# Two graph layers over one adjacency matrix: the first sweep by block columns, tile pieces stationary

**Profiler page.** The page is one execution under the profiler, slowest core; times in us unless marked ns, Lnnn a source line. Parts: engine busy times, 40 slices in busy tenths (PEclk is TensorE's granted clock), DMA queues, the critical chain, the costliest instruction groups (busy, mean ns, idle before and its releaser), DMA issues.

```text
span 1813.5 us, 16886 instructions
## 1 busy us (share of the span) xinstructions
PE 1640.0 (90%) x6136; PEld 1116.5 (62%) x6136; DVE 1206.5 (67%) x1550; ACT 754.2 (42%) x904; POOL 167.5 (9%) x177
## 2 busy tenths in 40 slices
PE   0247789999999999977999999999999999999996
PEld 0123344444444444436788888888888878888885
DVE  1444556767767854636776666466465999999996
ACT  5554332220000000014554545444444777777774
POOL 0000000000000000012110000000000011111111
PEclk9778899999999999988999999999999999999998
DMA  9999999998987769326777665666565999999991
GB/s 384 421 421 421 421 421 401 389 399 357 403 362 310 277 244 383 122 102 220 267 257 271 260 234 208 239 248 232 208 235 225 422 419 420 398 388 387 395 397 77
DMA packets 85906, 573.38 MB, mean 316 GB/s; under 512 B 10400, under 2 KB 10656, under 8 KB 20288
## 3 DMA queue, kind: packets, MB, share of 16 engines
q1 hardware_dynamic: 76320, 541.23, 74.9%
q0 software_dynamic: 9504, 31.07, 4.7%
HBM read 556.79 MB, written 15.47 MB: 316 GB/s over the span
## 4 chain that ended last, share of the span: by engine, by line
PE 77%; DMA 11%; DVE 8%; issue 2%; ACT 1%; POOL 1%; SPq 1%; ACTq 0%; DVEq 0%
PE acc L677 29%; PE acc L701 15%; PE acc L703 15%; PE acc L702 15%; DMA lent<-adj_tiles 7%; DVE low L820 3%; DMA own<-adj_tiles 2%; DMA own<-adj_far 1%; DMA lent<-adj_far 1%; DVE run L831 1%; PE turned L613 1%; ACT high L720 1%; DVE stats L798 1%; PE mixed L644 1%; PE acc L691 1%
## 5 line engine op out<-in xcount | busy, mean ns | idle before, releaser
L701 PE MATMUL acc<-high,feat_high 128*128 128x512 f32 x1336 | 529.8, 397 | 17.6 <-DVE feat_low L912 9.4
L677 PE MATMUL acc<-lent,feat 128*128 128x512 f32 x1168 | 525.5, 610 | 20.3 <-DVE feat L868 14.5
L703 PE MATMUL acc<-high,feat_low 128*128 128x512 f32 x1336 | 523.1, 392 | 0.0
L702 PE MATMUL acc<-low,feat_high 128*128 128x512 f32 x1336 | 522.6, 391 | 0.0
L820 DVE TENSOR_TENSOR low<-own,high 128x1024 fp32r<-128x1024 f32 x330 | 390.4, 1220 | 152.2 <-ACT high L720 150.8
L720 ACT CAST high<-own 128x1024 fp32r<-128x1024 f32 x330 | 338.3, 1054 | 212.8 <-PE acc L703 198.0
L677 PEld LDWEIGHTS acc<-lent,feat 128*128 128x128 f32 x1168 | 227.3, 196 | 305.6 <-issue 289.2
L831 DVE TENSOR_TENSOR run<-run,lent 128x2048 f32<-128x2048 f32 x135 | 309.4, 2292 | 133.9 <-DMA lent<-adj_tiles 128.4
L701 PEld LDWEIGHTS acc<-high,feat_high 128*128 128x128 f32 x1336 | 252.4, 189 | 71.7 <-issue 11.2
L703 PEld LDWEIGHTS acc<-high,feat_low 128*128 128x128 f32 x1336 | 252.2, 189 | 54.0
L702 PEld LDWEIGHTS acc<-low,feat_high 128*128 128x128 f32 x1336 | 252.7, 189 | 50.6
(11 more groups left out here) (69 smaller groups left out, 674.4 us busy)
## 6 DMA issues: line engine op xcount, KB each, us to landing
lent<-adj_tiles SPq DMA_DIRECT2D x237, 1024.0 KB, 11.9
own<-adj_tiles SPq DMA_DIRECT2D x197, 1024.0 KB, 6.7
lent<-adj_far SPq DMA_DIRECT2D x60, 1024.0 KB, 23.0
own<-adj_far SPq DMA_DIRECT2D x18, 1024.0 KB, 23.7
x_in<-x_rows POOLq DMA_DIRECT2D x32, 256.0 KB, 6.4
sums_rows<-stage POOLq DMA_DIRECT2D x27, 256.0 KB, 6.3
sums_in<-sums_rows POOLq DMA_DIRECT2D x27, 256.0 KB, 8.9
x_t<-x_cols SPq DMA_DIRECT2D x16, 256.0 KB, 15.6
```

The costliest lines, as they stand in the source:

```text
L677: mm = nc.tensor.matmul(bank, feat0[:, j * Q + q, :], raw(n)[:, q * T:(q + 1) * T], start=(u == plan.first[g] and q == 0), stop=(u == plan ...
L701: nc.tensor.matmul(bank, f_high, a_high[:, chunk], start=(u == plan.first[g] and q == 0), stop=False)
L702: nc.tensor.matmul(bank, f_high, a_low[:, chunk], start=False, stop=False)
L703: mm = nc.tensor.matmul(bank, f_low, a_high[:, chunk], start=False, stop=(u == plan.last[g] and q == Q - 1))
```

**Timings so far.**

| what | value |
| --- | --- |
| time, median of 3 runs | 1814.25 us (1811.89 to 1814.79) |
| the profiled execution's own time | 1815.33 us |
| its span in the trace | 1813.5 us |
| TensorE matmul (PE) busy | 1640.0 us, 90% of the span |
| TensorE weight loads (PEld) busy | 1116.5 us, 62% |
| VectorE (DVE) busy | 1206.5 us, 67% |
| ScalarE (ACT) busy | 754.2 us, 42% |
| GpSimd (POOL) busy | 167.5 us, 9% |
| DMA | 573.38 MB, mean 316 GB/s |
| mean granted TensorE clock | 0.966 of full speed |

**Computes.**

```python
fc = x @ W0 + b0                                  # layer 0
d = jnp.sum(adj, axis=1)
s = 1.0 / (jnp.sqrt(d) + 1e-8)
x = layernorm(x + (adj * s[:, None] * s[None, :]) @ fc)

hat = adj + jnp.eye(8192)                         # layer 1
t = 1.0 / jnp.sqrt(jnp.sum(hat, axis=1))
y = (hat * t[:, None] * t[None, :]) @ (x @ W1) + b1
x = layernorm(x + jax.nn.relu(y))
```

**Patch.** Sweep 1 goes by block columns. Phase r loads row r from the diagonal to the right (near and far tiles) mixed with the panel of column r-1, which is all tiles of that column below the diagonal. When a column's features are ready, TensorE takes its near tiles and its panel. The pieces (128x128) of a tile are now stationary, and what is moved is 128 features beside a column of ones, 129 columns; so the sums of a row's left part come out of the same matmuls, and VectorE adds only the tiles from the diagonal to the right. Each half of a tile gets a PSUM bank of its own, which VectorE copies or adds ("flush") to sums in SBUF; these have rows on the partitions and need no transposing. The sums of nine rows go through DRAM. Far columns are listed one by one in the layout of the far tiles, so that the number of near tiles can differ by column: 3 for columns up to 11, then 2, 2, 2 and 6. Sweeps 2 and 3 keep their matmuls.

```diff
-NEAR = [3] * NB
+NEAR = [3] * 12 + [2, 2, 2, 6]
-LENT1_SLOTS = 16
+H_SLOTS, LENT1_SLOTS = 4, 14
+W = P + 1
+SPILLED, NAT_AT = 9, 7
+PANEL_TAIL = 3
+FOLDED, SCALED, NEAR_EVERY, FLUSH_LAG = 2.0, 4.0, 1.2, 0.6
...
+def phase(r):
+    near = [(1, r, j) for j in range(r, NB) if early(r, j)]
+    far = [(0, r, t) for t in range(far_width(r) // T)]
+    panel = [(1, i, r - 1) for i in range(r, NB)] if r else []
+    half = len(far) // 2
+    row = far[:half] + near + far[half:]
+    if not panel:
+        return row
+    kept = min(PANEL_TAIL, len(panel) - 1)
+    middle = panel[:len(panel) - kept]
+    spread = sorted([((k + 0.5) / len(row), 1, e) for k, e in enumerate(row)] +
+                    [((k + 0.5) / len(middle) if k else 0.3 / len(row), 0, e) for k, e in enumerate(middle)])
+    return [e for _, _, e in spread] + panel[len(panel) - kept:]
...
+        ready = [end + SCALED for end in self.row_end]
+        steps = []
+        for j in range(NB):
+            steps.append((self.row_end[j] + FOLDED, 0, "row", j, j))
+            for k in range(held(j) + 1):
+                steps.append((ready[j] + NEAR_EVERY * k, 1, "near", j - k, j))
+            for i in range(j + 1, NB):
+                steps.append((max(number[(1, i, j)] + 0.5, ready[j]), 2, "panel", i, j))
...
+                if u < plan.natives:
+                    pe.wait_ge(feat0_ready, j + 1)
+                    pe.wait_ge(tile_landed[plan.slot[n]], 16 * plan.landings[n])
+                    for half in range(2):
+                        v = 2 * u + half
+                        bank = acc[v % BANKS]
+                        if v >= BANKS:
+                            pe.wait_ge(visit_flushed, v - BANKS + 1)
+                        for c in range(HQ):
+                            rows = slice((half * HQ + c) * P, (half * HQ + c + 1) * P)
+                            for q in range(Q):
+                                mm = nc.tensor.matmul(bank[:, c * W:(c + 1) * W], raw(n)[:, q * T:(q + 1) * T][:, rows],
+                                                      feat0[:, j * Q + q, :], start=(q == 0), stop=(q == Q - 1))
+                        mm.then_inc(halves_used, 1)
+                    continue
...
-                    for q in range(Q):
-                        mm = nc.tensor.matmul(bank, feat0[:, j * Q + q, :], raw(n)[:, q * T:(q + 1) * T],
-                                              start=(u == plan.first[g] and q == 0),
-                                              stop=(u == plan.last[g] and q == Q - 1))
...
+                elif kind == "flush":
+                    _, r, j, _ = takes[i]
+                    before = [u for u in plan.row_takes[r] if u < i]
+                    for half in range(2):
+                        v = 2 * i + half
+                        summed = acc[v % BANKS][:, :HQ * W].rearrange("p (c f) -> p c f", c=HQ)
+                        part = nat(r)[:, half * HQ:(half + 1) * HQ, :]
+                        dve.wait_ge(halves_used, v + 1)
+                        if before:
+                            dve.wait_ge(visit_flushed, 2 * before[-1] + half + 1)
+                            ins = nc.vector.tensor_tensor(part, part, summed, ALU.add)
+                        else:
+                            ins = nc.vector.tensor_copy(part, summed)
+                        ins.then_inc(visit_flushed, 1)
...
+                    if i > 0:
+                        dve.wait_ge(visit_flushed, 2 * plan.left_takes[i][-1] + 2)
+                        then(nc.vector.tensor_tensor(far[:, :], far[:, :], nat(i)[:, :, P], ALU.add))
...
+                    nc.vector.memset(feat0[:, i * Q:(i + 1) * Q, P:W], 1.0)
...
+                elif kind == "prepare":
...
+                    for q in range(Q):
+                        ins = nc.vector.scalar_tensor_tensor(
+                            out=x_in[:, r, q, :], in0=early_sums[:, q, :P], scalar=scale[:, i, 0, q:q + 1],
+                            in1=x_in[:, r, q, :], op0=ALU.mult, op1=ALU.add)
+                    ins.then_inc(prepared, 1)
```

More of the change, by code:

```diff
@@ L42, in early, with far_columns @@
     return i + held(j) >= j
+def far_columns(i):
+    return [j for j in range(i, NB) if not early(i, j)]
 def far_width(i):
-    return T * len([j for j in range(i, NB) if not early(i, j)])
+    return T * len(far_columns(i))
 def far_pieces(i, t):
@@ L85, in __init__ @@
     def __init__(self):
-        self.loads = [e for i in range(NB) for e in row_order(i)]
+        self.loads, self.row_end, self.phase_start = [], [], []
+        for r in range(NB):
+            self.phase_start.append(len(self.loads))
+            self.loads += phase(r)
+            needed = [n for n, (sweep, i, j) in enumerate(self.loads) if i == r]
+            self.row_end.append(max(needed))
         self.loads += [(2, i, j) for i in reversed(range(NB - 1)) for j in reversed(range(i + 1, NB))]
@@ L90, in __init__ @@
         self.takes, self.pe_before, self.degree_at = [], {}, []
-        needs, order = [], []
-        def take(sweep, i, j, layers, scaled=False):
-            n = number[(sweep, i, j)]
[L97 to L117, removed]
+        ready = [end + SCALED for end in self.row_end]
@@ new lines, in __init__ @@
+        steps = []
[5 more added lines that the diff above has]
+                steps.append((max(number[(1, i, j)] + 0.5, ready[j]), 2, "panel", i, j))
+        needs, order = [], []
+        reached = 0
+        for place, _, kind, i, j in sorted(steps):
+            reached = max(reached, place)
+            if kind == "row":
+                self.pe_before.setdefault(len(self.takes), []).extend([("features0", j), ("degree", j)])
+                self.degree_at.append(len(self.takes))
+                continue
+            needs.append(min(-int(-reached // 1), NB * NB - 1))
+            order.append(reached)
+            self.takes.append((number[(1, i, j)], i, j, (0,)))
@@ L118, in __init__ @@
+        self.natives = len(self.takes)
+        for sweep, i, j in self.loads[NB * NB:]:
+            n = number[(sweep, i, j)]
+            needs.append(max(n, needs[-1]))
+            order.append(max(n, order[-1]))
+            self.takes.append((n, i, j, (0, 1) if sweep == 2 and not early(i, j) else (1,)))
         self.end = len(self.takes)
         self.needs = needs
+        self.row_takes = {i: [u for u in range(self.natives) if self.takes[u][1] == i] for i in range(NB)}
+        self.left_takes = {i: [u for u in self.row_takes[i] if self.takes[u][2] < i] for i in range(NB)}
@@ L122, in __init__ @@
+        for i in range(SPILLED):
+            assert max(self.takes[u][2] for u in self.row_takes[i]) < i + NAT_AT
         self.group = []
@@ L126, in __init__ @@
             for layer in layers:
[L127 to L130, removed]
+                if u >= self.natives:
+                    kind = "late0" if layer == 0 else ("right1" if j > i else "left1")
+                    g = of[layer] = (kind, i)
+                    first.setdefault(g, u)
+                    self.last[g] = u
             self.group.append(of)
@@ L142, in __init__ @@
         for i in reversed(range(NB)):
-            end = self.last[("late0", i) if i in self.late_rows else ("early0", i)]
+            end = self.last[("late0", i)] if i in self.late_rows else self.row_takes[i][-1]
             need = feature_needed[i]
@@ L176, in __init__ @@
             used[b] += 1
+        self.visits_before = [max(v for v in range(2 * self.natives) if v % BANKS == b) + 1 for b in range(BANKS)]
         lo_order = []
         for u, (n, i, j, layers) in enumerate(self.takes):
-            key = (order[u] + SPLIT_LAG, 0.3)
+            key = (order[u] + (FLUSH_LAG if u < self.natives else SPLIT_LAG), 0.3)
             lo_order.append(max(key, lo_order[-1] if lo_order else key))
@@ L187, in __init__ @@
         self.lent_again = last_late0
-        self.natives = len([u for u in self.takes if self.loads[u[0]][0] == 1])
         holds = [None] * (OWN_SLOTS + LENT1_SLOTS + LENT3_SLOTS)
@@ L204, in free_at, with short @@
                 return needs[self.take_of[m]]
-            s = min(usable, key=lambda s: (free_at(s), s))
-            assert free_at(s) < n, (n, s, free_at(s))
+            def short(s):
+                return s < OWN_SLOTS or s - OWN_SLOTS in SHORT_HELD
+            fit = [s for s in usable if free_at(s) < n]
+            assert fit, (n, self.loads[n], [free_at(s) for s in usable])
+            lasting = sweep == 1 and j >= i and j >= LASTING
+            s = min(fit, key=lambda s: (lasting and short(s), free_at(s), s))
             self.slot.append(s)
@@ L210, in __init__, with last_on @@
             holds[s] = n
+        def last_on(slots):
+            return max([u for u in range(self.natives) if self.slot[self.takes[u][0]] - OWN_SLOTS in slots])
+        self.feature_clear = {}
+        for i in range(NB):
+            over = [H_SLOTS + (o - NAT_BYTES) // (TILE * 4) for o in (i * T * 4, NB * T * 4 + i * T * 4) if o >= NAT_BYTES]
```

(133 more changed lines are left out.)

166 lines of the change are left out of this document (80 added, 86 removed).

**Predicted.** Sweep 1 was taken as bound by transfers early and TensorE later; overlapping them saves 62 us (end at 742 instead of 804 us), the passage into sweep 2 10 us more, giving 1742 us, range 1712 to 1785.

**After the run.** New time over old: 0.9745, so faster.

The kernel went from 1813.88 us (median of 4 runs) to 1766.52 us (median of 4, 1766.01 to 1769.72): a ratio of 0.9745, with a 95% interval of 0.9733 to 0.9757. That is 47.4 us less, in the forecast range and 24.5 us above the forecast 1742. The profiled executions have spans of 1813.5 and 1764.2 us.

The account below looks back on a forecast made before the run.

Parts of the forecast that it names:

- Two limits that added up now overlap: Sweep 1: by rows, transfer-bound and TensorE-bound halves add up; block columns give much work early; sweep 1 saves 62 us.
- The price of a tile: Sweep 1, stationary tile pieces: weight loads hide, 0.111 us a record, about 3.58 us a tile instead of 3.44.
- The rival: Sweep 1: sustained loads and matmuls cannot overlap, 6.9 us a tile, over 1,200 us; kernel some 2,250 us; slower 0.09.
- VectorE stays off the path: Sweep 1: VectorE loses some 120 sums of 2.28 us, gains 356 flushes of at most 0.45 us each, without bounding.
- The end of sweep 1: From row 5 complete at 364 us: 17 for degree chain and lag, 354 for 99 tiles; 742 us with stalls.
- The passage into sweep 2: Between 800 and 900 us: six tiles behind row 15's own cover part of TensorE's 19 us idle, saving 10 us.
- Sweeps 2 and 3 keep their bounds: After sweep 1: sweeps 2 and 3 stay bound as before, with no saving or loss forecast there.

**Why the prediction was right, and where its sum was off.**

The main cause of the gain is the order of the blocks. With the left part of each row loaded beside the row again, in place of the panel of the column before it, and all else as changed, the kernel took 1848.58 us instead of 1766.52. Not all of these 82 us is the overlap that the prediction spoke of: that run also pauses for features at the head of eight rows, and with its dearer tiles it takes 36 us more than the kernel before. The part of the overlap is read at 300 us, up to where DMA is full in all three: 57.2 tiles are done with block columns, 38.8 with the order put back and 39.5 before, and 18.4 tiles are some 66 us; what that run's pauses before 300 us cost is in this too and was not separated. VectorE's relief is not the cause by itself: leaving 120 of its sums out of the kernel before gave 1812.17 beside 1812.21 us; in the new order this was not tried. Nor is the exchange of operands: with the features stationary in the new order the kernel took 1756.65 us, so stationary tile pieces cost some 9 us.

- **Two limits that added up now overlap: right.** The prediction held that the order by rows gives TensorE little work while the transfers are the limit, and much when they are not. In the first 300 us DMA is full before and after the change; TensorE works 170.9 us of them before and 224.5 after, and only 173.5 with the order put back. At 389 us 63 tiles are done before the change and 80 after it. Seventeen tiles of 3.43 us are 58 us of head start. Of these 37.0 are left at the end of sweep 1: the 98 tiles still to come are 0.14 us dearer each (14 us), and the other 7 us go to small matmuls and waits, of which the changed kernel has more from there on.
- **The price of a tile: right.** Float32 pairs of a weight load and a matmul with 128 columns, seen in a burst of eight in the trace before, gave 0.111 us a record and 3.58 us a tile. After the change 178 tiles run at 3.574 us (median distance of starts, 32 records), 111.7 ns a record, though one weight load's record lasts 192 ns: loads run under the matmuls, and that holds for hundreds of records in a row. The rival, loads that cannot overlap and over 1,200 us of sweep 1, fell with this. The Trainium skill, "TensorE: Matmul & The Clock Gate", section "Back-to-back issue gap", says that in a stream of loads and matmuls both set the spacing and are pipelined, and gives about 81 ns for 128 columns without naming a number type. This trace agrees on the overlap; on the spacing the measurement decides, 111.7 ns a float32 record.
- **VectorE stays off the path: right.** The prediction held that 356 flushes in place of some 120 sums leave VectorE with time to spare. A flush of 128x258 takes 0.42 us, 356 of them some 150 us, and VectorE is busy 51 of 100 us in the stretch from 500 to 600 us, where TensorE is full. The estimate of at most 0.45 us a flush held by its margin: the rate that it names, 2.28 us for 2048 columns, gives 0.29 for 258.
- **The end of sweep 1: the step that was off.** The prediction took 17 us from the completion of row 5 to the first tile of column 5, 354 us for the 99 tiles left from there, and 7 us for stalls, so sweep 1 would end at 742 us. Column 5 starts at 385.6 us (381 by the sum) and the sweep ends at 766.9. The 381.3 us between are 99 x 3.574 = 353.8 for the tiles, as forecast; 10 x 1.69 = 16.9 for the features and degree matmuls of columns 6 to 15, which TensorE does itself and for which the sum had no term; 6.3 for two waits for features late in the sweep, where a column has too few tiles to cover the time from its last tile to its features; 1.3 for matmuls of layer 1 placed between the last tiles; and 1.7 for 3.4 us at a granted clock of 0.5. These make 380.0. Once TensorE is the limit, its small matmuls count in full; the 7 us allowed for stalls covered less than half of them. The rest of the miss is the start of column 5, 4.6 us later than the sum had it; why was not looked into.
- **The passage into sweep 2: right, and more came than it named.** The forecast was 10 us from six near tiles behind the last diagonal tile; from the end of sweep 1 to the 101st matmul of sweep 2 the change saved 17.9 us. With three near tiles in every column the same passage saved 6.4 us, so the deeper last column gives 11.5 of the 17.9. In exchange sweep 1 ends 4.5 us later with it, and the whole kernel gains 7 us by it (1766.52 instead of 1773.47 us). What gives the other 6.4 us was not tried by itself.
- **"Sweeps 2 and 3 keep their bounds": right for sweep 3, off by 5.8 us for sweep 2.** From its 101st matmul to its end sweep 2 takes 545.9 us instead of 540.1; 4.9 of the 5.8 us lie in the regular spacing of its matmuls. The change had kept these matmuls, but it laid the low features of layer 0 (the low part of their split) in rows of 129 numbers, beside the column of ones. With the high features, in rows of 128, in their place it took 538.8 us; that this third matmul then has the weights of the first two may help too, and was not separated.

The misses cancel only in part: 62 us were forecast in sweep 1 and 37.0 came, 10 in the passage and 17.9 came, 0 after it and -5.8 came. That is 49.1 of 72 in the two traces.

**What to carry to other kernels.**

Where one stretch is bound by transfers and a later one by an engine, compare what each resource does in both; work that can be brought forward into the idle time of the full-transfer stretch is what there is to gain, less what the change makes dearer behind it. Here TensorE worked 53.6 us more in the first 300 us, and sweep 1 ended 37.0 us earlier. When the sum is made for an engine that will be the limit, count every instruction of that engine, the small ones between the large too. And an order of loads carries its own order of the other engines: the old order put back with VectorE's sums behind the flushes took 1899.15 us, with the near tiles moved to the middle 1848.58, still with pauses for features that the block columns do not have.

**What the runs showed of the hardware.**

- Weight loads of 128x128 float32 hide under matmuls of only 129 columns, over a whole sweep: 111.7 ns a record, while 258 columns under the same kind of load take 3.48 us a tile instead of 3.574. With twice as many weight loads for the same columns, and the operands exchanged, a tile is 3% dearer.
- Where float32r weights lie in rows of 129 numbers (516 bytes) instead of 128, the matmuls of layer 0 in sweep 2 start 231 ns apart instead of 227 (mean of the starts in the trace). A tile has four chunks of 128 columns; those of chunk 0, whose rows begin at multiples of 16 bytes, lose 2 to 3 ns around the load of the low features, those of chunks 2 and 3 5 to 6 ns, and chunk 1 lies between on the mean. In tiles that serve both layers the matmuls of layer 1, whose weights lie as before, also start 229 ns apart instead of 227; in tiles of layer 1 alone nothing changes (227.6). The Trainium skill, "SBUF — State Buffer", section "Door 1: The DMA port swizzle (why `[64,N]` ≈ `[32,N]`)", speaks of 16-byte lines and a price for each line begun. No run here shows that this is the reason.
- Waits of some 4 us at every row's end cost twice. With the old order by rows and VectorE's sums behind the flushes, TensorE was busy 87 of 100 us between 400 and 500 us because of pauses, and the granted clock of that stretch was 0.91: 17 us at 1.2 GHz behind the pauses, the rest at 2.4. With the block columns TensorE was full there and the clock at 1.00. Not every pause came with a lower clock: near 80 us in the changed kernel TensorE paused 1.16 us in every 4.97, and the granted clock stayed at 2.4 GHz from 57 to 97 us.
